# Copying all rows to the output without SBUF, with the bias added by the DMA engines

## The edit

The `base` pipeline through SBUF goes. The rows are cut into 20 blocks of 500 (1,000 KB each). For each, SyncE issues one DRAM-to-DRAM copy from `x` to the output. When it has landed, POOL issues a second DMA, whose source is a constant tile `bo_wide` (the bias twice in each partition) and which adds what it reads to what stands in the output (`accum_op=ALU.add`). DVE and POOL add no bias any more. Six blocks go in the prologue, six in stage A (one every second tile, the copies at tiles 0 to 10, the additions at tiles 2 to 12), eight in stage B (one each tile, the copies at steps 2 to 9, the additions at steps 3 to 10). The loops of stage A on SyncE and POOL are unrolled over 16 tiles. The bias tile for the sources' rows in stage C is now a part of `bo_wide`.

```diff
-CH = 1024
-FLAT = N * D // P
-NCH = -(-FLAT // CH)
-FIRST = 12
-REST = NCH - FIRST - NT
+BR = 500
+NB = N // BR
+FIRST = 6
+REST = 8
...
-        base = pair("base", [P, CH + 2 * H])
+        base = pair("base", [P, 2 * D + 2 * H])
...
-            eng.dma_start(bo_rot[:, :], bass.AP(bo2.tensor, 0, [[0, P // 8], [D // 8, 8], [1, D]]))\
-               .then_inc(d_bias, 16)
+            eng.dma_start(bo_wide[:, :], bo2.partition_broadcast(P)).then_inc(d_wide, 16)
...
-            def base_load(c, b):
-                w = chunk_width(c)
-                wait(eng, base_out[b], dma_count(c - 2, b))
-                eng.dma_start(base[b][:, 0:w], x_flat[:, bass.ds(c * CH, w)]).then_inc(base_in[b], 16)
-
-            def base_store(c, b, added, n):
-                w = chunk_width(c)
-                wait(eng, added, n)
-                eng.dma_start(out_flat[:, bass.ds(c * CH, w)], base[b][:, 0:w]).then_inc(base_out[b], 16)
-
-
-            base_load(0, 0)
-            base_load(1, 1)
-            base_store(0, 0, g_base, 1)
-            with eng.Fori(0, (FIRST - 2) // 2) as k:
-                for b in range(2):
-                    base_load(2 * k + 2 + b, b)
-                    base_store(2 * k + 1 + b, 1 - b, g_base, 2 * k + 2 + b)
+            def base_copy(c):
+
+                eng.wait_ge(base_in[c % 2], 16 * (c // 2)) if c > 1 else None
+                eng.dma_start(chunk(out, c).rearrange("n d -> (n d)").rearrange("(p f) -> p f", p=P),
+                              chunk(x, c).rearrange("n d -> (n d)").rearrange("(p f) -> p f", p=P))\
+                   .then_inc(base_in[c % 2], 16)
+
+            for c in range(FIRST):
+                base_copy(c)
 
             def step_a(tau, b):
-                if real(tau):
-                    base_load(FIRST + tau, b)
-                if isinstance(tau, int) and tau == 0:
-                    base_store(FIRST - 1, 1, g_base, FIRST)
-                elif real(tau - 1):
-                    base_store(FIRST + tau - 1, 1 - b, v_base, tau)
+                if isinstance(tau, int) and FIRST <= FIRST + tau // 2 < NB - REST and tau % 2 == 0:
+                    eng.wait_ge(as_h, tau + 1)
+                    base_copy(FIRST + tau // 2)
...
-            over_tiles(eng, 2, step_a, PEEL_A + 6)
+            over_tiles(eng, 2, step_a, NT - 4)
...
-                    base_load(FIRST + NT + tau - 2, b)
-                if isinstance(tau, int) and 0 <= tau - 3 < REST:
-                    base_store(FIRST + NT + tau - 3, 1 - b, v_base, NT + tau - 2)
+                    base_copy(NB - REST + tau - 2)
...
-            eng.wait_ge(d_bias, 80)
-            with eng.Fori(0, FIRST // 2) as k:
-                for b in range(2):
-                    add_bias(eng, 2 * k + b, b, g_base)
+            def base_add(c):
+
+                eng.wait_ge(base_in[c % 2], 16 * (c // 2 + 1))
+                eng.dma_start(chunk(out, c).rearrange("(p r two) d -> p r (two d)", r=2, two=2),
+                              bo_wide[0:BR // 4, :].unsqueeze(1).broadcast_to([BR // 4, 2, 2 * D]),
+                              accum_op=ALU.add).then_inc(base_out, 16)
+
+            eng.wait_ge(d_wide, 16)
+            for c in range(FIRST):
+                base_add(c)
...
+                if isinstance(tau, int) and FIRST <= FIRST + (tau - 2) // 2 < NB - REST and tau >= 2 and tau % 2 == 0:
+                    base_add(FIRST + (tau - 2) // 2)
...
+                if isinstance(tau, int) and 0 <= tau - 3 < REST:
+                    base_add(NB - REST + tau - 3)
...
-                if real(tau):
-                    add_bias(eng, FIRST + tau, b, v_base)
...
-                if isinstance(tau, int) and 0 <= tau - 2 < REST:
-                    add_bias(eng, FIRST + NT + tau - 2, b, v_base)
```

More of the change, by code:

```diff
@@ L73, in sent_with @@
     return NT * (step - 1) // (PEEL - 1), NT * step // (PEEL - 1)
-def chunk_width(c):
-    return FLAT - c * CH if isinstance(c, int) and c == NCH - 1 else CH
 def over_tiles(eng, lag, step, peel=PEEL):
@@ L112, in gnn_kernel, with chunk @@
     SCALE = 1.0 / math.sqrt(DH)
-    x_flat = x.rearrange("n d -> (n d)").rearrange("(p f) -> p f", p=P)
-    out_flat = out.rearrange("n d -> (n d)").rearrange("(p f) -> p f", p=P)
+    def chunk(rows, c):
+        return rows[BR * c:BR * (c + 1), :]
     ctx = ExitStack()
@@ L154, in gnn_kernel @@
         bf2_sb = sb("bf2_sb", [P, 4])
-        bq_sb, bk_sb, bv_sb, bo_sb = (sb(n, [P, D]) for n in ("bq_sb", "bk_sb", "bv_sb", "bo_sb"))
-        bo_rot = sb("bo_rot", [P, D])
+        bq_sb, bk_sb, bv_sb = (sb(n, [P, D]) for n in ("bq_sb", "bk_sb", "bv_sb"))
+        bo_wide = sb("bo_wide", [P, 2 * D])
+        bo_sb = bo_wide[:, 0:D]
         key_row = sb("key_row", [P, EP])
@@ L283, in gnn_kernel @@
         d_wf, d_wl0, d_wl1 = sem("d_wf"), sem("d_wl0"), sem("d_wl1")
-        d_init, d_bias = sem("d_init"), sem("d_bias")
+        d_init, d_bias, d_wide = sem("d_init"), sem("d_bias"), sem("d_wide")
         g_const = sem("g_const")
@@ L291, in gnn_kernel @@
             sem(n) for n in ("p_pre", "v_hid", "s_soft", "p_filt", "s_filt"))
-        base_in, base_out, v_base, g_base = sems("base_in"), sems("base_out"), sem("v_base"), sem("g_base")
+        base_in, base_out = sems("base_in"), sem("base_out")
         a_x = sems("a_x")
@@ L320, in gnn_kernel @@
                 "vs carry vw cum den o oTp oTs yp yv yg").split())
[L322 to L331, removed]
         def high_rows(eng, s):
@@ L371, in _ @@
             eng.dma_start(table.rearrange("(p f) one -> p (f one)", p=P), norow_i).then_inc(d_init, 16)
-            for dst, src in ((bq_sb, bq), (bk_sb, bk), (bv_sb, bv), (bo_sb, bo2[:, 0:D])):
+            for dst, src in ((bq_sb, bq), (bk_sb, bk), (bv_sb, bv)):
                 eng.dma_start(dst[:, :], src.partition_broadcast(P)).then_inc(d_bias, 16)
@@ L451, in _ @@
             over_tiles(eng, 4, step_b, REST + 4)
+            eng.wait_ge(base_out, 16 * NB)
             for b in range(2):
-                eng.wait_ge(base_out[b], 8 * NCH)
                 eng.wait_ge(b_x1c[b], 8 * NT)
@@ L527, in step_a @@
                             pick("ea", tau - 2, b, edge_i, [a_drec]), ROWS, a_drec[b])
+                if isinstance(tau, int) and FIRST <= FIRST + (tau - 2) // 2 < NB - REST and tau >= 2 and tau % 2 == 0:
+                    base_add(FIRST + (tau - 2) // 2)
                 for t in spread(tau - 2, PEEL_A + 2):
                     scatter(skey, rank_s[:, t:t + 1], key_col_i[:, t:t + 1], ROWS, g_skey)
-            over_tiles(eng, 5, step_a, PEEL_A + 4)
-            eng.wait_ge(d_bias, 80)
+            over_tiles(eng, 5, step_a, NT - 4)
+            eng.wait_ge(d_bias, 48)
             eng.wait_ge(v_sorted, 1)
@@ L539, in step_b @@
                     gather(xg[b][:, :], x, pick("xb", tau, b, sx_i, [b_x]), N, b_x[b])
+                if isinstance(tau, int) and 0 <= tau - 3 < REST:
+                    base_add(NB - REST + tau - 3)
                 for t in spread(tau, REST + 2):
                     scatter(table, srow_i[:, t:t + 1], slot_i[:, t:t + 1], N, g_table)
-            over_tiles(eng, 2, step_b, REST + 2)
+            over_tiles(eng, 2, step_b, REST + 4)
             eng.wait_ge(v_sorted, 2)
@@ L577, in step_c @@
                 if isinstance(tau, int) and tau == 0:
+                    eng.wait_ge(base_out, 16 * NB)
                     for q in range(2):
-                        eng.wait_ge(base_out[q], 8 * NCH)
                         eng.memset(va[q][:, D:D + H], 1.0).then_inc(g_ones, 1)
```

## The computation

```python
h = relu(layernorm(x))
x = x + gnn0(h, src, dst, ...)            # changes only the rows in src
h = relu(layernorm(x))
x = x + (o @ Wo.T + bo)                   # o: attention over the edges, 0 where no edge ends
```

## The kernel as it stood

| | before |
|---|---|
| time, median of 3 runs | 756.34 us (753.73 to 757.61) |
| span of the profiled execution (its own time is not listed apart) | 751.5 us |
| busy PE / DVE / ACT / POOL | 504.5 / 477.3 / 285.2 / 384.6 us |
| moved by the DMA engines | 98.76 MB |
| HBM read / written | 62.50 / 41.54 MB |

### One profiled run, no edit

The page is one execution under the profiler, slowest core; times in us unless marked ns, Lnnn a source line. Parts: engine busy times, 40 slices in busy tenths (PEclk is TensorE's granted clock), DMA queues, the critical chain, the costliest instruction groups (busy, mean ns, idle before and its releaser), DMA issues. The chain is left out here.

```text
span 751.5 us, 9436 instructions
## 1 busy us (share of the span) xinstructions
PE 504.5 (67%) x2180; PEld 284.0 (38%) x2180; DVE 477.3 (64%) x1170; ACT 285.2 (38%) x449; POOL 384.6 (51%) x466
## 2 busy tenths in 40 slices
PE   5788344654565713446614457999999999999972
PEld 2745233443443511223302233444444444444431
DVE  8667555535566664557755455777777787788750
ACT  1725222222222552548941222435444443444300
POOL 2434646664455563554348776445555554555210
PEclk9989566677577765557866679999999999999996
DMA  6566687786977656896642332212121112111000
GB/s 186 192 198 200 199 226 259 169 156 98 256 185 210 144 103 261 235 307 216 217 151 77 108 114 77 60 44 58 44 74 44 57 55 61 44 57 58 22 24 9
DMA packets 47415, 98.76 MB, mean 131 GB/s; under 512 B 20463, under 2 KB 21379, under 8 KB 46606
## 3 DMA queue, kind: packets, MB, share of 16 engines
q1 hardware_dynamic: 31394, 62.05, 28.9%
q0 software_dynamic: 16000, 36.47, 16.8%
HBM read 62.50 MB, written 41.54 MB: 138 GB/s over the span
## 5 line engine op out<-in xcount | busy, mean ns | idle before, releaser
L873 PE MATMUL bank<-WT,hT 128*128 128x512 f16 x480 | 114.1, 389 | 0.0
L932 PE MATMUL bank<-WA,base 128*128 128x512 f32 x160 | 75.6, 616 | 15.2 <-DVE base L1299 14.5
L854 PE MATMUL bank<-Pt,mask 128*128 128x512 f32 x40 | 33.6, 935 | 53.1 <-DVE Pt L1156 22.1
L873 PEld LDWEIGHTS bank<-WT,hT 128*128 128x128 f16 x480 | 46.6, 100 | 50.9 <-issue 4.9
L478 POOL DMA_INDIRECT xg<-x_dram,idx_all x40 | 45.6, 1140 | 35.3 <-POOL idx_all L493 31.6
L330 DVE TENSOR_TENSOR base<-base,bo_rot 128x1024 f32<-128x1024 f32 (+1 forms) x28 | 33.2, 1187 | 46.8 <-DMA base<-x_dram 46.8
L873 PE MATMUL bank<-WT,M 128*128 128x512 f16 x240 | 56.0, 384 | 0.0
L827 PE MATMUL bank<-ident,hd 128*128 128x128 f32 x20 | 7.9, 396 | 71.0 <-DVE hd L1057 71.0
L572 POOL TENSOR_TENSOR WT<-WT,bo_sb 128x512 f32<-128x512 f32 x20 | 25.2, 1262 | 58.9 <-issue 44.7
L932 PEld LDWEIGHTS bank<-WA,base 128*128 128x128 f32 x160 | 29.5, 195 | 50.6 <-issue 30.1
L1043 DVE BATCH_NORM_STATS2 st<-xg 128x6 f32<-128x512 f32 x20 | 13.8, 692 | 49.6 <-DMA xg<-x_dram,idx_all 49.6
(11 more groups left out here) (251 smaller groups left out, 1453.3 us busy)
## 6 DMA issues: line engine op xcount, KB each, us to landing
base<-x_dram SPq DMA_DIRECT2D x39, 512.0 KB, 4.9
out_dram<-base SPq DMA_DIRECT2D x39, 512.0 KB, 6.0
Pt<-psort_scratch SPq DMA_DIRECT2D x20, 256.0 KB, 3.7
x1c_scratch<-XO SPq DMA_DIRECT2D x20, 256.0 KB, 2.4
XO<-drec_scratch SPq DMA_DIRECT2D x1, 2542.0 KB, 13.7
XO<-skey_scratch SPq DMA_DIRECT2D x1, 1271.0 KB, 14.8
WA<-wq_dram SPq DMA_DIRECT2D x1, 1024.0 KB, 9.6
WA<-wk_dram SPq DMA_DIRECT2D x1, 1024.0 KB, 6.9
```

What stands on the lines that cost most here:

```text
L854: eng.matmul(banks[q][:, :], mask[q][:, :], Pt[q][:, :], start=True, stop=True).then_inc(bp_cum, 1)
L873: last = eng.matmul(bank[:, :], h_parts[:, a, k * C:(k + 1) * C], w_parts[:, w, c, k, :], start=(k == 0 and i == 0), stop=(k == 3 and i == 2))
L932: last = eng.matmul(banks[7][:, :], oT[b][:, k * C:(k + 1) * C], wo_sb[:, k, :], start=(k == 0), stop=(k == 3))
```

## Expected

Latency of transfers was taken to pace the tiles of stages A and B. From 756 us, less 12 in stage A, plus 20 in stage B, with the prologue about even, came 764 us, range 737 to 795.

## Measured

Run time went up by 12.4%.

The changed kernel takes 849.47 us (median of 4 runs, 848.71 to 850.37) against 755.04 us before in the same session: ratio 1.1238, 95% interval 1.1197 to 1.1279. It is slower by 94 us, and the profiled execution by 96.5 us (848.0 against 751.5).

A forecast was written before the change was run, and what follows sets the result against it.

The forecast's parts named there:

- the price of the addition: All 20 additions: 72 us of all engines if adding costs as a copy does, 143 us if double, at 286 GB/s.
- 215 against 143: DMA time of all engines: 215 us after (copy once, 72, plus doubly priced addition, 143) against 143 before (copy passing twice).
- The first twelve tiles of stage A: Stage A, tiles one to twelve: near even, as POOL has additions to issue and gathers can queue behind them.
- The last eight tiles: Stage A, after the last addition at tile 12: about 1.5 us gained on each tile, 12 us.
- the relief: Stage A: DMA engines and DVE freed by the change should give the last eight tiles about 1.5 us each, 12 us.
- Stage B, which sums the messages by row: Stage B: 28 to 56 us more DMA time, a good half hidden by slack and DVE's vanished wait: 20 us more.
- The double price of adding: Additions: cost double a copy because they read the output as well as the tile, 143 us; an assumption no row shows.

## Afterwards

### Why the prediction was wrong

The prediction was 764 us, with a range of 737 to 795; measured were 849.5 us, 12.4% above the kernel before.

**Main cause.** The pattern of each addition, 125 partitions with two pieces of 4 KB, puts its 1,000 KB on five of the 16 DMA engines. In the changed kernel 11 of an addition's 16 completions came at 169.9 to 174.5 us and five at 190.5 to 191.2 us. A gather issued behind it waited for the same five engines, and DVE's wait for gathered rows in stage A, the stage that computes the messages, rose from 49.6 to 141.6 us. With the 500-row blocks and the copies kept, but each addition issued as 448 rows from 112 partitions and 52 rows from 52, the kernel took 1.0277 times the time before in place of 1.1238. With blocks of 512 rows and 128 partitions it took 1.0271. So for additions the uneven spread is 9.7 of the 12.4 points, about 73 us. For a DMA that only writes the bias it is 6.3 points (1.0565 against 0.9935).

The Trainium skill, "DMA: Bandwidth & Descriptors", section "Why a DMA increments its semaphore by 16 and not by 1", says that a transfer is given to the largest number of engines up to 16 that divides the size of the slowest dimension on both sides, and that a DMA issued from GpSimd has a completion from all 16 whatever its shape. By that rule 125 gives 5 and 112 or 128 give 16; the traces agree, with five late completions of 16 for 125 partitions and none for 112 and 128. The section also names an exception, direct copies issued from GpSimd that use 16 engines with the partitions shared out rounded up; these DMAs did not fall under it, neither adding nor only writing (five late completions of 16 in both).

**The step that failed** was the price of the addition: "the addition takes 72 us if it costs as a copy does, 143 us if it costs double", both at 286 GB/s "with all engines". The doubling was near and the engines were not. The additions took 113.7 us of engine time in sum, below the 143 taken. A packet of 4,096 bytes took 328 ns when it added and 159 ns when it only wrote, near double, but a second DMA that only writes costs 60.3 us in sum and not 72. Together with the copy, which got cheaper, the DMA engines had about 28 us more to do (113.7 more in the software queue, 85.8 less in the hardware queue), where the prediction had 215 against 143, 72 us more. So the sum was overpriced, and the kernel was slower all the same: an addition that runs alone sits on five engines, 16.4 us of packets in place of about 5. The prediction divided bytes by a bandwidth and did not look at the shape that was to be spread; the range of 737 to 795 had no such case in it.

**The first twelve tiles of stage A were to "come out near even", though "gathers can queue behind them".** The mechanism was named and sized at nothing. DVE waited 20 to 24 us for a gather behind an addition five times (the longest 23.9 us), and stage A grew from 174.1 to 224.3 us. From the statistics of its first tile (DVE's first instruction on the gathered rows) to those of its 13th it took 157.6 us in place of 114.6.

**The last eight tiles were to gain 12 us.** In the changed kernel they lost 7 us: from the 13th to the 20th tile's statistics 66.7 us in place of 59.6, with a wait of 20.2 us behind the last addition in them. With 512-row blocks they took 55.4 us, a gain of 4 us, and with the additions left out 48.9 us, a gain of 11. So the relief is there, and even evenly spread additions take most of it. Stage A as a whole fell to 164.9 us with 512-row blocks, 9 us less where 12 were forecast, but about half of that came in the first twelve tiles, so the nearness is in part luck. (The times of stages are those of single executions in two sessions, which differ by 1% for the kernel before.)

**Stage B, which sums the messages by row, was to take 20 us more.** Measured were 47.7 us more. With 512-row blocks it was 25.4 us more (122.7 against 97.3 us), so for an even spread this term was near. The other 22 us of stage B (145.0 less 122.7) go with the spread: DVE's wait for gathered rows there was 49.4 us with 500-row blocks and 29.9 us with 512-row blocks (5.4 us before the change), that for the sorted messages 38.9 and 34.7 us (6.1 us before). The forecast as a whole, 8 us slower, was too low for an even spread too: the 512-row kernel took 767.8 us against 747.9 us before in the same session, 19.9 us more.

**The double price of adding, taken as likelier.** As a price it came near: with 500-row blocks, writing the bias in place of adding it brought a packet of 4,096 bytes from 328 to 159 ns and the engine time of the 20 DMAs from 113.7 to 60.3 us. With an even spread, adding costs 25 us of the kernel's time (767.8 against 742.8 us). The Trainium skill, "Collectives: The Full Stack", section "The bandwidth ceiling: the fold count and why AG ≠ RS ≠ AR", puts the half rate of ReduceScatter, whose DMAs add, against AllGather, whose DMAs copy, down to two source reads; the factor of 1.9 here is like the page's ratio of 1.93. The reason that the prediction gave, that the DMA reads the output as well, is not shown: the profile counts 62.50 MB read from HBM before the change, with the adding and with the bias only written. If the addition reads the output's 20.5 MB, this count does not hold them.

**The relief.** Copying without SBUF is worth something: with the additions left out the kernel took 722.4 us against 747.9 before, 3.7% less. A second DMA that writes the bias, evenly spread, takes back 3.0 points of it, and adding in place of writing 3.4 more. In one session stage A took 149.0, 154.5 and 164.9 us and stage B 96.0, 109.9 and 122.7 us in these three kernels (nothing, a write, an addition). So even in its best form here, 1.0271 times the time before, the change loses.

### What to carry to other kernels

Before a large DMA is priced by its bytes, look at how its outer dimension divides. A round number of rows, 500, became 125 partitions of two pieces and went to five engines of 16; the 16 completion times of one DMA in the trace show it at once when it runs alone. The gathers behind it in the same queue landed with it on these five engines, so the cost shows at the gathers and not at the transfer. A falling DMA share (78% to 48% in stage A) with rising waits for DMA was the sign. A DMA that adds cost 1.9 times the engine time of one that writes here.

### What was not expected of the hardware

- The completions of one DMA can lie over 20 us apart (169.9 to 191.2 us for the addition issued at 166.15 us), and those of a later gather in the same queue split the same way: 11 at 175.0 to 176.2 us, five at 191.2 to 191.8 us.
- A DRAM-to-DRAM copy of 1,000 KB is 16 packets of 64,000 bytes, 2.8 us each (median). Beside the addition issued at 199.35 us, 11 packets of a copy started at 202.8 to 204.5 us and the other five at 207.6 us. The median landing of a copy was 9.4 us.
- Additions on five engines each can run side by side. The six of the prologue would need 98 us one after another at 16.4 us each, but all had landed 51 us after the first was issued (20.7 to 71.5 us). From 39 to 48 us 48 to 54 of their packets started in each us at 328 ns each, so that about 16 were in flight.
- Even when spread over 16 engines, additions in stage A landed 10.4 to 13 us after issue, although 16 packets of 328 ns are 5.2 us an engine. For the one issued at 79.58 us the packets tell the rest: they started 1.7 us after the issue, the first ones took until 83.9 us (2.65 us), and one packet of a block's copy, 2.43 us, ran on each engine in between. The last packets ended at 91.0 to 91.4 us and the last completion came at 92.1 us.
- POOL itself is busy 1.85 us for an addition from 125 partitions and 1.22 us for one from 128 (medians of 20 and 19).
